# The last stage of a vision tower: combine two groups ahead, norm and turn one group ahead

**Profiler page.** One profiled execution on the slowest core, in us unless ns is written; L12 is line 12 of the kernel. 1 busy time (PEld: TensorE's weight loads), 2 busy tenths in 40 slices (PEclk: granted clock), 3 DMA queues, 4 the chain that ended last, 5 costly groups with the idle time before them and its releaser, 6 DMA issues.

```text
span 718.7 us, 11493 instructions
## 1 busy us (share of the span) xinstructions
PE 469.6 (65%) x3135; PEld 419.2 (58%) x3136; DVE 342.5 (48%) x1088; ACT 224.3 (31%) x645; POOL 333.4 (46%) x417
## 2 busy tenths in 40 slices
PE   5941600088988538698988987560069999935676
PEld 5820500078888537588988886350059899932445
DVE  2698750023443282577878772840024444427332
ACT  0140200046666325023433443310025555512221
POOL 4377257714444336356756652077714444422000
PEclk9985655569999855777978965685569999986889
DMA  8997943111211145000000000111112221122001
GB/s 327 348 180 118 304 153 94 58 42 56 59 56 47 39 121 234 1 0 1 2 0 1 1 1 0 59 41 39 43 40 76 59 61 56 51 69 84 14 14 35
DMA packets 53289, 53.67 MB, mean 75 GB/s; under 512 B 10141, under 2 KB 48837, under 8 KB 52101
## 3 DMA queue, kind: packets, MB, share of 16 engines
q1 hardware_dynamic: 46853, 42.81, 20.7%
q0 software_dynamic: 6400, 10.42, 4.7%
HBM read 34.46 MB, written 18.73 MB: 74 GB/s over the span
## 4 chain that ended last, share of the span: by engine, by line
PE 46%; DVE 18%; POOL 15%; issue 9%; DMA 5%; ACT 4%; DVEq 2%; SPq 0%; ACTq 0%; POOLq 0%
PE M L1072 11%; POOL expert_in L799 10%; PE PS L1082 10%; PE M L940 4%; PE M L1157 4%; PE PS L981 3%; PE PS L1166 2%; DMA region<-in_x_dram 2%; POOL region L448 2%; PE M L850 2%; PE PS L1065 2%; PE M L875 1%; PE PS L967 1%; ACT scratch L1355 1%; DVE scratch L1573 1%
## 5 line engine op out<-in xcount | busy, mean ns | idle before, releaser
L1355 ACT ACTIVATE scratch<-M,expert_b 128x128 f32<-128x128 f32 x360 | 101.5, 371 | 125.8 <-PE M L1072 125.7
L823 POOL DMA_INDIRECT expert_out<-scratch,rows_now x90 | 86.8, 964 | 88.5 <-DVE scratch L1795 73.8
L1072 PE MATMUL M<-scratch 128*128 128x128 f32 x720 | 103.8, 290 | 6.7 <-DVE scratch L1775 3.7
L1082 PE MATMUL PS<-region,scratch 128*128 x720 | 98.4, 280 | 10.6 <-ACT scratch L1355 9.2
L1072 PEld LDWEIGHTS M<-scratch 128*128 128x128 f32 x720 | 91.2, 199 | 15.8 <-issue 8.1
L1082 PEld LDWEIGHTS PS<-region,scratch 128*128 128x128 f32 x720 | 89.0, 195 | 13.3 <-issue 13.1
L799 POOL DMA_INDIRECT expert_in<-normed,choice x72 | 74.5, 1034 | 23.0 <-issue 21.5
L1065 PE MATMUL PS<-identity,scratch 128*128 128x128 f32 x90 | 14.8, 287 | 99.2 <-DMA scratch<-expert_in 99.2
L1065 PEld LDWEIGHTS PS<-identity,scratch 128*128 128x128 f32 x90 | 11.2, 149 | 99.7 <-DMA scratch<-expert_in 53.9
L1775 DVE COPY scratch<-region 128x512 f32 x90 | 40.9, 456 | 32.8 <-PE M L1072 27.0
L940 PE MATMUL M<-region 128*119 128x136 f32 x266 | 50.0, 362 | 0.0
(11 more groups left out here) (248 smaller groups left out, 861.9 us busy)
## 6 DMA issues: line engine op xcount, KB each, us to landing
region<-in_L_ffn_ew_dram SPq DMA_DIRECT2D x2, 4096.0 KB, 15.7
expert_in<-packed_heads SPq DMA_DIRECT2D x11, 516.0 KB, 12.2
scratch<-expert_in SPq DMA_DIRECT2D x22, 258.0 KB
region<-in_L_ffn_w_dram SPq DMA_DIRECT2D x2, 2048.0 KB, 24.0
region<-in_x_dram SPq DMA_DIRECT2D x2, 1920.0 KB, 16.7
region<-expert_out SPq DMA_DIRECT2D x8, 238.0 KB
scratch<-expert_out SPq DMA_DIRECT2D x8, 238.0 KB
expert_out<-scratch,rows_now POOLq DMA_INDIRECT x90, 2.2
```

The source lines that it names most:

```text
L823: pool.indirect_dma_start(out=ys_dram, out_offset=bass.IndirectOffsetOnAxis(ap=rows_now[:, grp % 2, g:g + 1].bitcast(U32), axis=0), in_=ys ...
L1072: ins = pe.matmul(M[:, slot, P * c:P * (c + 1)], w1_now[:, slot % 2, P * c:P * (c + 1)], xsT[:, slot, :], start=True, stop=True)
L1082: ins = pe.matmul(y_bank[slot], hidT[:, slot, P * c:P * (c + 1)], W2[layer][:, bass.ds(expert, 1), c, :].rearrange("p a d -> p (a d)"), st ...
L1355: ins = act.activation(hidT[:, g, P * c:P * (c + 1)], M[:, g, P * c:P * (c + 1)], (ACT.Gelu, ACT.Silu)[layer], bias=B1[layer][:, bass.ds(e ...
```

**Timings so far.**

| | before |
|---|---|
| median of 3 runs | 720.24 us |
| profiled execution, its own time | 720.48 us |
| its span in the profile | 718.7 us |
| first combine of the last stage begins (VectorE, L1507) | 645.31 us |
| last product ends (TensorE, L1166) | 715.09 us |
| from 655.05 to 716 us: TensorE busy | 45.95 of 60.95 us |
| the same stretch: VectorE busy | 22.35 us |
| the same stretch: ScalarE busy | 15.66 us |

**Computes.**

```python
h = layer_norm(x, ln_in_g, ln_in_b)
...
mix = jnp.einsum('bse,ebsd->bsd', comb, ey)          # top 2 of 16 experts
shared = (silu(h @ sw1 + sb1) @ sw2 + sb2) * 0.25
moe_out = mix + shared
fh = layer_norm(moe_out, ff_ln_g, ff_ln_b)
ff_out = silu(fh @ ff_w1 + ff_b1) @ ff_w2 + ff_b2    # 128 -> 512 -> 128
return x + moe_out + ff_out
```

**Patch.** VectorE combines two groups ahead of the group whose products are being made, and norms one group ahead. The normed tiles and their turned form get a second place each (`ff_xn`, `ff_xnT`; the second ones are `Rb`, unused by then, and free columns of `scratch`). TensorE turns group g + 1 behind the up product of group g and ahead of the down product of group g - 1, and waits for each bank of `M` by itself. ScalarE takes the turned tiles of group g + 1 behind the SiLU of group g. No computation is added or dropped.

```diff
@@ -212,6 +212,7 @@
         zeros = packed_heads[:].rearrange("p k x -> p (k x)")[:, 0:EMPTY_TILES * XW]
+        xnT_odd = scratch[:, 8672:8672 + G * TT].rearrange("p (g t) -> p g t", g=G)
         ff_hidT = scratch[:, 4864:4864 + 2 * FC * G * TT].rearrange("p (k c x) -> p k c x", k=2, c=FC)
@@ -465,6 +466,9 @@
         def z_of(p, g):
             return Rb[0:TT, 2 * (p % 2) + g, :]
+        ff_xn, ff_xnT = (xn, Rb), (xnT[:, :, 0:TT], xnT_odd)
         def is_zero(t0):
             return isinstance(t0, int) and t0 == 0
@@ -1146,18 +1150,28 @@
             experts(1)
-            def ff_up_group(grp, n):
+            def ff_turn(grp):
+                t0, n = G * grp, min(G, TILES[1] - G * grp)
+                if grp:
+                    pe.wait_ge(fT_sb, grp)
                 for g in range(n):
                     pe.wait_ge(zg_ready, LT[1] + G * grp + g + 1)
-                    ins = pe.transpose(xsT_bank[:, g, 0:TT], xn[0:TT, g, :], ident[0:TT, 0:TT])
+                    ins = pe.transpose(xsT_bank[:, g, 0:TT], ff_xn[grp % 2][0:TT, g, :], ident[0:TT, 0:TT])
                 ins.then_inc(fT_ps, 1)
+            def ff_up_group(grp):
+                n = min(G, TILES[1] - G * grp)
                 pe.wait_ge(fT_sb, grp + 1)
                 for c in range(FC):
-                    pe.matmul(M[:, c, 0:n * TT], fw1[:, P * c:P * (c + 1)], xnT[:, 0:n, 0:TT],
+                    if grp:
+                        pe.wait_ge(ff_hid, FC * (grp - 1) + c + 1)
+                    pe.matmul(M[:, c, 0:n * TT], fw1[:, P * c:P * (c + 1)], ff_xnT[grp % 2][:, 0:n, :],
                               start=True, stop=True).then_inc(ff_up, 1)
-            def ff_down_group(grp, n):
+            def ff_down_group(grp):
+                n = min(G, TILES[1] - G * grp)
                 pe.wait_ge(ff_hid, FC * (grp + 1))
                 if grp >= 2:
                     pe.wait_ge(combined, grp - 1)
@@ -1169,13 +1183,14 @@
                 ins.then_inc(ff_y, 1)
             pe.wait_ge(ff_loaded, 16 * 3)
+            ff_turn(0)
             for grp in range(GROUPS[1] + 1):
                 if grp < GROUPS[1]:
-                    if grp:
-                        pe.wait_ge(ff_hid, FC * grp)
-                    ff_up_group(grp, min(G, TILES[1] - G * grp))
+                    ff_up_group(grp)
+                if grp + 1 < GROUPS[1]:
+                    ff_turn(grp + 1)
                 if grp:
-                    ff_down_group(grp - 1, min(G, TILES[1] - G * (grp - 1)))
+                    ff_down_group(grp - 1)
         @block.scalar
         def _(act):
@@ -1379,15 +1394,26 @@
             experts(1)
             act.wait_ge(ff_loaded, 16 * 3)
+            def ff_take(grp):
+                n = min(G, TILES[1] - G * grp)
+                act.wait_ge(fT_ps, grp + 1)
+                if grp >= 2:
+                    act.wait_ge(ff_up, FC * (grp - 1))
+                act.activation(ff_xnT[grp % 2][:, 0:n, :], xsT_bank[:, 0:n, 0:TT], ACT.Identity,
+                               bias=ff_norm[:, 1:2], scale=ff_norm[:, 0:1]).then_inc(fT_sb, 1)
+            ff_take(0)
             for grp in range(GROUPS[1]):
                 n = min(G, TILES[1] - G * grp)
-                act.wait_ge(fT_ps, grp + 1)
-                act.activation(xnT[:, 0:n, 0:TT], xsT_bank[:, 0:n, 0:TT], ACT.Identity,
-                               bias=ff_norm[:, 1:2], scale=ff_norm[:, 0:1]).then_inc(fT_sb, 1)
                 for c in range(FC):
                     act.wait_ge(ff_up, FC * grp + c + 1)
+                    if grp >= 2:
+                        act.wait_ge(ff_y, grp - 1)
                     act.activation(ff_hidT[:, grp % 2, c, 0:n * TT], M[:, c, 0:n * TT], ACT.Silu,
                                    bias=ff_b1[:, c:c + 1]).then_inc(ff_hid, 1)
+                if grp + 1 < GROUPS[1]:
+                    ff_take(grp + 1)
         @block.vector
         def _(dve):
@@ -1834,12 +1860,12 @@
             def norm_mixed(grp):
                 t0, n = in_group(grp)
                 dve.wait_ge(rstd_ready, NORMS + grp + 1)
-                if grp:
-                    dve.wait_ge(fT_ps, grp)
+                if grp >= 2:
+                    dve.wait_ge(fT_ps, grp - 1)
                 for g in range(n):
                     slot = G * (grp % 2) + g
-                    dve.tensor_scalar(xn[0:TT, g, :], tile(Z, t0 + g, TT), mv[0:TT, slot, 0:1], rs[0:TT, slot:slot + 1],
+                    dve.tensor_scalar(ff_xn[grp % 2][0:TT, g, :], tile(Z, t0 + g, TT), mv[0:TT, slot, 0:1], rs[0:TT, slot:slot + 1],
                                       ALU.subtract, ALU.mult).then_inc(zg_ready, 1)
                 both = Z[0:TT, t0:t0 + n, :]
                 dve.wait_ge(zg_ready, LT[1] + t0 + n)
@@ -1853,10 +1879,13 @@
                                   .rearrange("p (g d) -> p g d", d=D), Z[0:TT, t0:t0 + n, :], ALU.add).then_inc(combined, 1)
             mix(0)
+            mix(1)
+            norm_mixed(0)
             for grp in range(GROUPS[1]):
+                if grp + 2 < GROUPS[1]:
+                    mix(grp + 2)
                 if grp + 1 < GROUPS[1]:
-                    mix(grp + 1)
-                norm_mixed(grp)
+                    norm_mixed(grp + 1)
                 if grp:
                     add_last(grp - 1)
             add_last(GROUPS[1] - 1)
```

**After the run.** Faster: a run takes 2.8% less time than it did.

The kernel takes 700.2 us (four runs, 699.57 to 702.0), against 720.91 us for the kernel before (four runs, 718.37 to 722.63). The ratio is 0.972, with a 95% interval of 0.9684 to 0.9755. The profiled execution took 700.13 us, with a span of 698.4 us, where the one before had a span of 718.7 us.

What follows compares the result with a forecast made beforehand. In the last 70 us VectorE and TensorE wait for each other, no engine full. Ups, downs, turns, waits and the last add sum to 42.2 us from 655.08, 18.4 us gained, perhaps one or two more: 701.2 us, range 697.5 to 705.5.

Steps and rivals of the forecast that it cites:

- most of the gain is idle time: Last 70 us: most of the gain is idle time, such as TensorE's waits of 4.82 us and 4.03 us.
- some is up products that had run at a lower clock behind the waits: Last 70 us: some of the gain is up products that ran at a lower clock behind waits, now 3.46 us.
- The forecast's condition: Up products of the last 70 us should stay at 3.46 us if TensorE stays busy.
- The first up product: First group of the last 70 us: starts where it did, at 655.08, and keeps its 6.17 us.
- The one wait of 0.6 us: Group 4, combined only after the first down product: add, combine and norm take 4.03 us against an up of 3.46.
- The three turns at about 1.0 us: TensorE's chain in the last 70 us: three turns counted at about 1.0 us; the fast clock may give more.
- The second up product: TensorE's chain: 2.2 us to the second up product, as before; an earlier second turn may give more.
- The up products put at 3.46 us: TensorE's chain in the last 70 us: three up products counted at 3.46 us.
- the one of three tiles: TensorE's chain in the last 70 us: one up product of three tiles, counted at 2.6 us.
- The sum: First up product's start to the end: 42.2 us, ending near 697.3 instead of near 715.7, a gain of 18.4 us.
- the figure: Whole kernel: predicted time of 701.2 us, with a range of 697.5 to 705.5.
- The forecast's other side: Last 70 us: later groups' combines or loads become the waits, clock low, 722 us; within 0.5%: 0.03, slower: 0.01.

**Why the prediction was right.**

The forecast was 701.2 us, in a range of 697.5 to 705.5; the kernel took 700.2 us, against 720.91 us before it, ratio 0.972 (95% interval 0.9684 to 0.9755). An up product below is the first matrix product of a group (L1157 before, 128 to 512 features), a down product the second (L1166), and the turn the transposition ahead of the up product (L1152).

**The main cause is that VectorE's work for the next group left the path from one down product to the next up product.** Before, last add, combine, statistics and norm of the next group stood between the two, and TensorE waited 10.1 us for norms after the first group's; after, 0.8 us. The Trainium skill, "Perfetto Trace Analysis", section "Optimization Strategy", advises to find the gaps of the engine in question, see which semaphore ends them, and make what it depends on start sooner or end faster. The trace agrees with that reading: the work of VectorE in the stage is unchanged (22.34 us busy before, 22.45 after), and only its start was moved.

The whole gain takes both moves of VectorE. With the combine two groups ahead and the norm left where it was, the kernel took 710.66 us, and with norm and turn ahead and the combine directly in front of its norm 710.75 us, both against 722.92 us for the kernel before. In the stage of the traces, 70.36 us before and 49.31 us after, the first brings 10.24 us and the second 13.48 us, so each brings a part by itself. With both ahead, and TensorE's turn put back behind the down product, it took 700.65 us, ratio 0.9688 (0.9644 to 0.9731), whose interval overlaps that of the whole change. So TensorE's new order, the part that looks most like a pipeline, brings nothing that the times show. In the traces the stage is 1.7 us longer without it, but the runs of that kernel alone lie 5 us apart. Whether the second places of the normed and turned tiles are needed was not tried.

**How the gain divides.** From the start of the first up product to the end of the last add the kernel before needed 60.65 us and the kernel after 39.60 us. Of the 21.05 us, 12.24 us are idle time of TensorE and 8.81 us are busy time. The idle time is 9.2 us of waits for VectorE's norm and 3.0 us of waits for ScalarE. The forecast said that most of the gain is idle time and some is up products that had run at a lower clock behind the waits, and both came. The five up products cost 25.83 us before and 18.87 us after by the timelines, so 6.96 us of the busy time is theirs. Turns that no longer wait tile by tile for the norm give another 0.9 us (4.7 to 3.8 us); the rest is that neighbouring rows overlap at their modelled ends. That the clock is part of it was tried by itself: with the kernel before left in its order, and only unused matmuls put into three waits, the kernel took 717.51 us against 722.92 us, ratio 0.9942 (0.9909 to 0.9975), and two up products fell from 6.51 to 3.46 us and from 4.36 to 2.67 us. The third took 5.15 us in place of 5.34, although TensorE stood idle for no longer than 0.84 us at a time ahead of it. The forecast's condition, that up products stay fast if TensorE stays busy, is thus borne out by the outcome and by two of three products, not as a rule.

**The terms.** The forecast summed 42.2 us from the start of the first up product to the end; measured were 39.5 us (655.74 to 695.28). The first up product, which the forecast left at its 6.17 us, took 6.12 us. The one wait of 0.6 us that it left, for last add, combine of the last group and first norm, was put at 4.06 us together with the up product ahead of it; the two took 4.02 us. Three terms were sized too large. The three turns at about 1.0 us took 0.43, 1.00 and 0.31 us on the chain, since two of them found their tiles ready, 1.26 us less. The second up product was said to start 2.2 us behind the end of the first; it started 1.37 us behind it, as the turn no longer waits for ScalarE. The up products put at 3.46 us took 3.20 us where they follow another product directly, and the one of three tiles took 2.40 us in place of 2.6. The forecast named the first two as one or two microseconds to be had on top of the sum, and took 0.64 us of them into its figure. The sum stood for a gain of 18.4 us and the figure for 19.04 us, where the stage gained 21.05 us. That the kernel's time nevertheless came within 1.0 us of the figure is in part luck: in the profiled execution the stage began 0.66 us later than before, which took that much of the 2.0 us back, and the forecast had no term for it.

The forecast's other side, a stage whose waits only move and whose clock stays low, did not come: the granted clock was 1.00 (2.4 GHz) from 663 us to 696 us, the end of the stage.

**What to carry to other kernels.**

When one engine does the first and the last step of each group, its program order can decide the whole stage, as here: put the last step of an old group behind the first steps of new ones, far enough ahead that a dependent engine rarely finds its input missing. This kernel also gave two intermediates a second place each; what that brings by itself was not measured. Look at the order of the engine that releases the waits first; reordering the engine that waits brought nothing here that the times show, once its inputs came in time. And price a wait of TensorE with more than its length: here the removal of 12.2 us of idle time came with up products that were 7 us faster in all.

**What the hardware did that I had not expected.**

The granted clock does not follow from the length of the last wait. In the kernel with the combine alone moved, two up products stood behind the same idle times (1.13 us ahead of the turn, 0.84 us ahead of the up); one took 5.16 us and the other 3.46 us. With the waits filled, the same two idle times of 0.73 to 0.74 and 0.84 us were followed by 5.15 us once and by 3.46 us once. With norms and turns ahead and combines not, a wait of 2.44 us ahead of a turn was followed by a mean granted clock of 0.72 over 6 us, and the down product there took 5.22 us in place of 3.66; waits of 3.13 and 2.18 us later in the same trace were followed by a clock of 1.00. With both ahead and the turn behind the down product, the later turns found all their tiles ready (0.57 us for four), no more than 0.84 us of idle time stood ahead of each up product behind them, and all of these ran at 1.00.

The Trainium skill, "TensorE: Matmul & The Clock Gate", section "A second HAM failure mode: psum-queue depth-cycling", tells of a kernel in which short idles between groups of matmuls, frequent enough, made the clock go back and forth. The trace of the filled waits fits that in part: the clock fell there (a mean of 0.76 from 676.9 to 684.1 us) though no idle time was longer than 0.84 us between 663.87 us and the slow up product, but the same idle times ahead of the next up product left it at 1.00. What decides between the two levels at equal waits stays open; no run here was made for it.
